# Attention loop with a two-step job order: both steps' scores and maxima first, then both steps' weighted values

**Trace summary.** One profiled execution on the slowest core, in us unless ns is written; L12 is line 12 of the kernel. 1 busy time (PEld: TensorE's weight loads), 2 busy tenths in 40 slices (PEclk: granted clock), 3 DMA queues, 4 the chain that ended last, 5 costly groups with the idle time before them and its releaser, 6 DMA issues.

```text
span 147.3 us, 2836 instructions; the slowest of 8 cores (145.0 to 147.3 us)
## 1 busy us (share of the span) xinstructions
PE 127.7 (87%) x1090; PEld 58.8 (40%) x1090; DVE 118.2 (80%) x168; ACT 95.2 (65%) x154; POOL 61.4 (42%) x83
## 2 busy tenths in 40 slices
PE   5839799261999869989989989989989999999992
PEld 2228599250766511222322322322322223224991
DVE  1778999899789997689989989989989985461562
ACT  4037683270064694698889989888988989996000
POOL 8800493698600897970660750841922002000000
PEclk9986999995599985799999999999999999999999
DMA  4999961843007987001001001001201001012102
GB/s 118 210 270 326 331 205 43 244 100 76 0 4 242 223 171 294 2 4 36 0 0 38 2 0 40 0 0 45 66 0 36 0 7 35 0 40 53 45 13 73
DMA packets 10974, 12.50 MB, mean 85 GB/s; under 512 B 1216, under 2 KB 8912, under 8 KB 10704
## 3 DMA queue, kind: packets, MB, share of 16 engines
q1 hardware_dynamic: 10960, 12.31, 28.7%
HBM read 9.41 MB, written 2.89 MB: 84 GB/s over the span
## 4 chain that ended last, share of the span: by engine, by line
PE 55%; ACT 17%; DVE 16%; issue 7%; DMA 2%; ACTq 0%
PE psum L906 19%; PE psum L854 10%; PE psum L878 10%; ACT probs L550 10%; PE psum L890 5%; PE psum L929 5%; ACT q_stack L542 4%; PE psum L795 2%; DMA res<-x 2%; DVE parts L657 2%; DVE unit_max L719 2%; ACT xnT L474 1%; DVE rope_b L652 1%; DVE ln L601 1%; DVE w_gu_high L624 1%
## 5 line engine op out<-in xcount | busy, mean ns | idle before, releaser
L719 DVE TENSOR_REDUCE unit_max<-psum 128x2 f32<-128x1024 f32 (+1 forms) x73 | 76.1, 1087 | 9.1 <-PE psum L854 8.7
L550 ACT ACTIVATE probs<-psum 128x1024 f32<-128x1024 f32 (+1 forms) x75 | 64.6, 902 | 10.4 <-PE psum L878 9.6
L906 PE MATMUL psum<-probs,v_aug 128*32 128x256 f32 x512 | 42.0, 402 | 0.5 <-ACT probs L550 0.3
L854 PE MATMUL psum<-k_stack,q_stack 51*128 51x512 bf16 x128 | 31.6, 400 | 7.3 <-DVE gu L688 4.1
L878 PE MATMUL psum<-q_stack,k_stack 51*128 51x512 bf16 x128 | 26.6, 396 | 1.0 <-ACT gu L533 0.6
L402 POOL CAST neg_parts<-neg_max 128x8 bf16<-128x8 f32 x8 | 1.7, 218 | 45.6 <-DVE neg_max L726 45.6
L906 PEld LDWEIGHTS psum<-probs,v_aug 128*32 128x32 f32 x512 | 10.3, 109 | 19.5 <-issue 15.8
L878 PEld LDWEIGHTS psum<-q_stack,k_stack 51*128 51x128 bf16 x128 | 6.5, 93 | 28.8 <-issue 14.0
L854 PEld LDWEIGHTS psum<-k_stack,q_stack 51*128 51x128 bf16 x128 | 8.9, 95 | 18.7 <-ACT probs L550 11.3
L391 POOL TENSOR_TENSOR w_gu_low<-gu,w_gu_high 128x512 fp32r<-128x512 f32 x10 | 13.7, 1398 | 4.0 <-DVE w_gu_high L624 4.0
L890 PE MATMUL psum<-x_high,w_gu_high 128*128 128x256 f32 x40 | 12.5, 312 | 3.0 <-POOL w_gu_low L391 2.7
(11 more groups left out here) (93 smaller groups left out, 139.6 us busy)
## 6 DMA issues: line engine op xcount, KB each, us to landing
gu<-wgu SPq DMA_DIRECT2D x10, 256.0 KB, 7.9
w_dn<-wdn SPq DMA_DIRECT2D x1, 1280.0 KB, 8.0
res<-x SPq DMA_DIRECT2D x4, 256.0 KB, 4.8
xn<-weights_by_expert SPq DMA_DIRECT2D x1, 1024.0 KB, 6.5
heads_out<-heads SPq DMA_DIRECT2D x8, 128.0 KB, 1.7
q_stack<-q_stacks SPq DMA_DIRECT2D x8, 96.0 KB, 3.6
k_stack<-k_stacks SPq DMA_DIRECT2D x16, 48.0 KB, 2.9
q_stacks<-parts SPq DMA_DIRECT2D x1, 384.0 KB, 4.1
```

Source lines behind the costliest of these rows:

```text
L550: act.activation(probs[:, i % PSLOTS, part * BLK:(part + n) * BLK], psum[:, bank:bank + n, :].rearrange("p b n -> p (b n)"), ACT.Exp, scal ...
L719: nc.vector.tensor_reduce(unit_max[:, g % 2, a * OT + qt, part:part + n, kh], psum[:, bank:bank + n, :], AX.X, ALU.max).then_inc(max_done, 1)
L854: last = nc.tensor.matmul(pb((PLACE["max", m] + e) % RING), q_stack[rows, p, t, a, qt * P:(qt + 1) * P], k_stack[rows, p, kh * BLK:(kh + 1 ...
L906: last = nc.tensor.matmul(pb(COLLECT)[h * VW:(h + 1) * VW, 0:OWN], v_aug[:, v // 2 * 2 + e, kt, :], probs[:, i % PSLOTS, h * OWN:(h + 1) * ...
```

**Old kernel.**

| quantity | value |
|---|---|
| time, median of 3 runs | 149.08 us (149.04 to 149.72) |
| profiled execution, its own time | 149.13 us |
| its span on the slowest core (core 1) | 147.3 us |
| spans of the eight cores | 145.0 to 147.3 us |
| TensorE (PE) busy | 127.7 us, 87% |
| VectorE (DVE) busy | 118.2 us, 80% |
| ScalarE (ACT) busy | 95.2 us, 65% |
| GpSimd (POOL) busy | 61.4 us, 42% |

**Task.**

```python
xn = _layernorm(x)                                    # x: 2 x 1024 x 256
# attention: 32 query heads, 8 key/value heads, head size 8
scores = einsum('bqhd,bkhd->bhqk', rope(Q), rope(K)) / sqrt(8)
probs = softmax(scores, axis=-1)
attn = einsum('bhqk,bkhd->bqhd', probs, V).reshape(b, s, 256) @ Wo.T
# feed-forward: a shared part and 8 experts, two of them chosen per token
out = x + attn + ffn(xn)
```

**Modification.** Steps are taken in twos. On TensorE, step a (even) and b = a + 1 used to run as score a, max a, values a - 2, score b, max b, values b - 2. Now they run as score a, max a, score b, max b, values a - 2, values b - 2. Values take no place in the ring, so every other job keeps its bank, and the order on the other engines is the same as before, as they act only on the values job that ends a head, an odd one.

```diff
-    for i in range(STEPS + LAG):
-        if i < STEPS:
-            jobs.append(("score", i))
-        if i % KT == TURN_AT and i // KT + 1 < KV:
-            jobs.append(("turn", i // KT + 1))
-        if LEAD + i < MAXIMA:
-            jobs.append(("max", LEAD + i))
-        if i >= LAG:
-            jobs.append(("values", i - LAG))
+    for first in range(0, STEPS + LAG, 2):
+        for i in (first, first + 1):
+            if i < STEPS:
+                jobs.append(("score", i))
+            if i % KT == TURN_AT and i // KT + 1 < KV:
+                jobs.append(("turn", i // KT + 1))
+            if LEAD + i < MAXIMA:
+                jobs.append(("max", LEAD + i))
+        jobs += [("values", i - LAG) for i in (first, first + 1) if i >= LAG]
     return jobs + [("out", t) for t in range(OT)]
```

**Outcome.** Run time went up by 4.6%.

| quantity | before | after |
|---|---|---|
| time, median of 4 runs each on the same chip | 149.40 us (149.04 to 149.85) | 156.38 us (156.12 to 156.52) |
| span on the slowest core | 147.3 us | 154.4 us |
| TensorE busy | 127.7 us, 87% | 125.5 us, 81% |
| ScalarE busy | 95.2 us, 65% | 94.2 us, 61% |

The changed kernel takes 1.0464 times as long (95% interval 1.0425 to 1.0503): 7.0 us more, slower as forecast, but short of the range, which began at 157.0.

The account below looks back on a forecast made before the run. No engine is full in steps 0 to 51; a loop through TensorE and ScalarE sets the pace. 20 x 0.57 + 6 x 0.2 = 12.6 us lost, about 0.6 returned, leaves 12.0: 161.1 us, between 157 and 164.5.

Parts of the forecast that it names:

- The main cause: Steps 0 to 51: max b waits for the exponential of step a; two values blocks, not one, enter that loop; 12.6 us lost.
- the size of the loss per pair: Pair of steps without a turn, up to step 51: 2.97 us in place of 2.40, 0.57 us more, in 20 pairs.
- Two values blocks at 0.57 us each: TensorE behind the held max b: from the start of the values to the next score, twice 0.57 us.
- The pair with the copy of a head: Not set apart in the forecast: counted among the 20 pairs without a turn, at 0.57 us lost each.
- The plain pair of before at 2.40 us: Loop before the change: 1.38 us between exponentials plus 1.02 us for the exponential itself, 2.40 us for two steps.
- The pair with a turn: Six of 26 pairs: ScalarE's 1.18 us of extra work mostly fills the gap; an estimated 0.2 us lost in each.
- Behind step 52: From step 52 on nothing waits like this; values are held less often behind a head's copy: about 0.6 us may return.
- The way to the other side: Over 52 steps: short bank wait, TensorE without stalls, 1.11 us a step in place of 1.20, 144.4 us; chance of faster 0.03.

**Why the time got longer, and less than predicted.**

The prediction said that a loop sets the pace of a pair of steps, a (even) and b: the second matmul of max b waits for a PSUM bank that the exponential of step a must first read; TensorE takes its jobs in order, so the values behind the held matmul, and the next score behind them, wait too; and that score feeds the next such exponential. It said that the change puts two values blocks into this loop where one was, for 12.0 us in all, to 161.1 us. The measured time is 156.38 us against 149.40, 7.0 us more.

**The main cause was right and is shown.** The changed kernel is slower because of the bank wait of max b on the exponential of step a, with the values blocks of both steps queued behind it. In its trace a plain pair, one without a turn and without ScalarE's copy of a finished head, takes 2.83 us, against 2.48 and 2.41 before: 1.02 for the exponential, 0.37 to 0.38 from its end to the values, 1.00 for both blocks, 0.44 from the score to the next exponential. Two pairs of measurements carry it. An extra half-width exponential in 13 pairs, at step a, made the kernel 6.7 us slower (163.04 us); the same 13 at step b changed nothing (156.02 us). With that bank wait gone, by giving each odd max job one bank in place of two, while order, exponentials, values and VectorE's columns stayed (left out is one max matmul of four per pair, which had run beside its neighbour; the exponential's scale was a tenth), the changed kernel took 143.63 us, and the old order with the same edit 146.44 us. From score 14 to score 52, where the clock is full on all cores, the new order took 4.67 us longer than the old one with the wait, and 0.57 us less without it. So values in twos cost nothing by themselves. The edit also took away score b's wait for a bank that VectorE reads, and brought both orders below the kernel before; that it is the wait on the exponential that costs rests on the extra exponentials and on the trace. The Trainium skill (Perfetto Trace Analysis, section Optimization Strategy) says that the same gap repeating on the engine that should be saturated can mean that there isn't enough SBUF or PSUM for the next tile. The trace agrees: TensorE's gap ahead of max b, 0.48 us in the pair shown, returns in plain pair after plain pair, and it is a bank that is missing.

**The step that failed is the size of the loss per pair**, 0.57 us for each pair without a turn; a head of eight steps lost 1.04 us and not 3 x 0.57 + 0.2 = 1.91. Four terms:

- *Two values blocks at 0.57 us each.* In the trace before, 0.57 us lie between a block's start and the score behind it, and the prediction doubled that. Back to back, two blocks take 1.00 us (97.34 to 98.34 in the trace after). The second adds only 0.43; the other 0.14 is paid once for both. A plain pair is therefore 2.83 us and not 2.97. Over three pairs of a head that is 0.42 us.
- *The pair with the copy of a head was taken as a plain one.* Before the change it took 2.97 us, not 2.40, as ScalarE was still behind from its 1.18 us of turn copies. In the trace before, the exponential of the odd step ahead of it began only at 106.42, and the max matmul of the even step, which waits for it, stood idle for 0.37 us, where in a plain pair the idle time ahead of such a matmul is under 0.1 us:

```profile
106.42 1.94 ACT L550 ACTIVATE probs<-psum 128x1024 f32<-128x1024 f32 x2
107.50 0.39 PE L854 MATMUL psum<-k_stack,q_stack 51*128 51x512 bf16 x1 [0.37 <-ACT probs L550]
```

  The new order takes 3.07 there. The loss is 0.10 us where 0.57 was predicted; 0.33 us of the difference are not yet in the point above.
- *The plain pair of before at 2.40 us.* That was read from a single pair. The two plain pairs of a head took 2.48 and 2.41, 0.10 us more together, by which the loss is smaller.
- *The pair with a turn:* 0.2 us predicted, an estimate without a row behind it, and 0.16 measured.

Together 0.42 + 0.33 + 0.10 + 0.04 = 0.89 us per head, and 1.91 - 1.04 = 0.87 are missing; the second plain pair after took 2.85 us, 0.02 more than 2.83. For the pairs of steps 14 to 51 the prediction comes to 14 x 0.57 + 5 x 0.2 = 9.0 us, and every core lost 4.67. That is where nearly all of the error lies: for steps 0 to 13 it comes to 3.6 us, and the mean of the cores is 2.98. Behind step 52, 0.6 us back were predicted and 0.40 came.

**The way to the other side did not happen.** It said that the wait is short and TensorE runs at 1.11 us a step. In the changed kernel TensorE stood for 0.48 us ahead of the held matmul of a plain pair. The pace it named exists: with the wait gone from the old order, half of the pairs took 2.21 us, 1.10 to 1.11 a step. But a head still took 9.63 us, 1.20 a step, as VectorE was then busy for 44.05 of 45 us.

**A second loop was overlooked.** The ring also holds a score: its second bank is the one that the maximum of two steps earlier occupied, so score b waits for VectorE. The prediction named the scores' exponential alone. The second loop did not bind in the two kernels compared. It did as soon as the values were moved. With both values blocks ahead of max b none was left behind the wait for the exponential, and the kernel was expected at 147 us; it took 160.89, since both blocks then stood between score b and the max b that the next score b waits for, 3.04 us a pair. With one block on each side of max b it took 152.56 us, as the loop over VectorE then needed 2.62 us. In each of these orders the longer of the two loops gave the pace of the plain pairs.

**The clock has a part in steps 0 to 13.** Some cores are granted 1.2 GHz for a spell there, between about 53 and 66 us. Before the change three cores had none, three had 3.4 us of it and two 6.8; after, three had 3.4 us and five 10.2. Among cores with 3.4 us the 14 steps took 19.8 us before and 21.65 after, 1.85 us more; the five with 10.2 us took 23.1. So about 1.85 of the 2.98 us of that stretch are lost at an equal spell, and the rest goes with longer ones. On the slowest core of before TensorE was busy for 2.76 of the 4.30 us ahead of the fall and for 6.73 of the 6.8 us of the spell; on that of after it was 3.76 of 5.40 and 9.92 of 10.2.

**What stays open.** It was not tested why the spells are longer in the changed kernel.

**What to carry to other kernels.**

When an in-order engine takes buffers from a ring, write down for each job which earlier reader its buffer waits for, and then what stands in the queue between the held job and the job that feeds that reader; work moved into that stretch lengthens every turn of the loop where that loop sets the pace, whatever the busy shares say. Do it for every reader, here ScalarE and VectorE: moving both blocks out of one loop put them into the next, and the kernel got slower still (160.89 us). Take the length of a loop from several of its turns, the irregular ones too, and don't double a block's row for two blocks in a row.

**What the runs showed of the hardware.**

A values block, four float32 matmuls of 256 columns on 32-column tiles of the array (eight records in the trace), takes 0.57 us up to a bf16 matmul behind it, and two blocks take 1.00 us. So 0.14 us of the 0.57 is paid once for each group of blocks and not for each block. Grouping saves that time on TensorE, but with the bank wait gone, where VectorE sets the pace, a head took 9.6 us in either order.

An extra exponential of 512 columns shows as 0.60 us in ScalarE's row but puts the next one off by 0.50 us, and lengthened a pair by 0.49 us where it stood in the loop: neighbouring rows of ScalarE overlap.

Grouping the values blocks did not change TensorE's clock in the steady part of the loop. The stretch from 70 to 115 us (stretch, its length, then busy us of PE, PEld, DVE, ACT and POOL, granted clock, DMA share, GB/s), before and then after:

```profile
70.00:115.00 45.00, 43.44 (x430) 12.77 (x427) 41.28 (x45) 39.70 (x53) 20.63 (x28) 1.00 0.06 19
```

```profile
70.00:115.00 45.00, 37.90 (x386) 12.86 (x385) 38.02 (x40) 35.97 (x48) 19.78 (x24) 1.00 0.07 19
```

The granted clock is at its full level, 2.4 GHz, in both, although TensorE is busy for 37.90 us of 45 in the new order and 43.44 in the old. The Trainium skill (Perfetto Trace Analysis, section Matmul Optimizations) says that matmuls should run back to back in batches, as the engine scales its power by use; no run here shows a gain in clock from the grouping, and in steps 0 to 13 the spells at 1.2 GHz were longer with it.
